# Graph attention on one core: scaling and rounding both halves of a group in one operation each

## The diff under test

The scaling of both halves of a group becomes one VectorE operation of 128x1024, with the PSUM bank read through a view that repeats it, and the rounding of both halves one ScalarE operation of 128x1024. The ring's places are laid out so that both halves can be written by one view; the semaphores uv32_ready and high_ready count groups and no longer halves. The low parts stay one operation for each half.

```diff
--- before.py
+++ after.py
@@ -106,8 +106,8 @@
         h_bound = sb("h_bound", [P, 1], f32)
         mean_h = sb("mean_h", [P, F], f32)
 
-        scaled_plus = sb("scaled_plus", [P, 2, 2 * R], f32)
-        both = sb("both", [P, 2, 2 * R], f32)
+        ring = sb("ring", [P, 2, 4 * R], f32)
+        scaled_plus, both = [ring[:, i, :].rearrange("p (i c) -> p i c", i=2) for i in range(2)]
         empty = sb("empty", [P, 2], f32)
         den = sb("den", [P, 2], f32)
         rden = sb("rden", [P, 2], f32)
@@ -142,11 +142,9 @@
         hn_t_low = uv_flat[:, low_start:low_start + N].bitcast(f32).rearrange("p (m n) -> p m n", n=NK * P)
         hn_t = [hn_t_low[:, m, :] for m in range(G // 2)] + [hn_t_high[:, m, :] for m in range(G // 2)]
         hn_t_parts = [t[:, GP * i:GP * (i + 1), :] for t in (hn_t_low, hn_t_high[:, :, :]) for i in range(2)]
-        ring2 = [t[:, :, :].rearrange("p i c -> p (i c)")[:, 0:NK * F].rearrange("p (k f) -> p k f", f=F)
-                 for t in (scaled_plus, both)]
-
-        uv32 = [[hn[:, 0, :, :], hn[:, 1, :, :]], [hn[:, 2, :, :], hn[:, 3, :, :]], ring2,
-                [uv_more[:, w, :, :] for w in range(2)]]
+        uv32 = [t.rearrange("p w (k f) -> p w k f", f=F) for t in (
+            hn[:, 0:2, :, :].rearrange("p w k f -> p w (k f)"), hn[:, 2:4, :, :].rearrange("p w k f -> p w (k f)"),
+            ring[:, :, 0:NK * F], uv_more[:, :, :, :].rearrange("p w k f -> p w (k f)"))]
         UVR = len(uv32)
         fallback, y, ymin, yexp, positive, xres, result = [
             hn[:, i // 2, 2 * (i % 2):2 * (i % 2) + 2, :] for i in range(7)]
@@ -334,7 +332,7 @@
 
             lo = uv[:, NK * gr:NK * gr + NK, UW * w + R:UW * w + R + F]
             hi = uv[:, NK * gr:NK * gr + NK, UW * w:UW * w + F]
-            return eng.tensor_tensor(lo, uv32[gr % UVR][w], hi, ALU.subtract)
+            return eng.tensor_tensor(lo, uv32[gr % UVR][:, w, :, :], hi, ALU.subtract)
 
 
         @block.sync
@@ -405,8 +403,8 @@
             for gr in range(G):
                 if gr % NT == 0:
                     den_lows(gr // NT)
+                pool.wait_ge(high_ready, gr + 1)
                 for w in range(1 if gr in LOW_DVE else 2):
-                    pool.wait_ge(high_ready, 2 * gr + w + 1)
                     low_part(pool, gr, w).then_inc(low_pool, 1)
             with pool.Fori(2, NI) as n:
                 for q in range(CH):
@@ -553,10 +551,9 @@
 
             def high_parts(gr):
 
-                for w in range(2):
-                    act.wait_ge(uv32_ready, 2 * gr + w + 1)
-                    act.activation(uv[:, NK * gr:NK * gr + NK, UW * w:UW * w + F],
-                                   uv32[gr % UVR][w], ACT.Copy).then_inc(high_ready, 1)
+                act.wait_ge(uv32_ready, gr + 1)
+                high = uv[:, NK * gr:NK * gr + NK, :].rearrange("p k (w c) -> p w k c", w=2)[:, :, :, 0:F]
+                act.activation(high, uv32[gr % UVR], ACT.Copy).then_inc(high_ready, 1)
 
             act.wait_ge(s2_turned_parts, XP)
             act.wait_ge(s2_step, 2)
@@ -888,15 +885,14 @@
                 if gr >= UVR:
                     dve.wait_ge(low_pool, lows_pool(gr - UVR))
                     dve.wait_ge(low_dve, lows_dve(gr - UVR))
-                h4 = work[gr % HB][:, :].rearrange("p (k f) -> p k f", k=NK)
-                for w in range(2):
-                    factor = bscaled[:, w, NK * gr:NK * gr + NK].rearrange("p (k o) -> p k o", o=1)\
-                        .to_broadcast([P, NK, F])
-                    dve.tensor_tensor(uv32[gr % UVR][w], h4, factor, ALU.mult).then_inc(uv32_ready, 1)
+                h4 = work[gr % HB][:, :].rearrange("p (o k f) -> p o k f", o=1, k=NK).to_broadcast([P, 2, NK, F])
+                factor = bscaled[:, :, NK * gr:NK * gr + NK].rearrange("p w (k o) -> p w k o", o=1)\
+                    .to_broadcast([P, 2, NK, F])
+                dve.tensor_tensor(uv32[gr % UVR], h4, factor, ALU.mult).then_inc(uv32_ready, 1)
 
             def low(gr):
 
-                dve.wait_ge(high_ready, 2 * gr + 2)
+                dve.wait_ge(high_ready, gr + 1)
                 low_part(dve, gr, 1).then_inc(low_dve, 1)
 
             codes(0, 0)
@@ -1028,7 +1024,7 @@
             def h_group(gr):
 
                 if gr >= HB:
-                    pe.wait_ge(uv32_ready, 2 * (gr - HB) + 2)
+                    pe.wait_ge(uv32_ready, gr - HB + 1)
                 for k in range(NK):
                     ins = pe.matmul(work[gr % HB][:, P * k:P * (k + 1)], hn_t[gr][:, P * k:P * (k + 1)],
                                     w_sb[:, :], start=True, stop=True)
```

## The computation

```python
h = max(layernorm(x), 0)                  # x: 8192 x 128
h = h @ W                                 # W: 128 x 128
s1 = h @ a[:128];  s2 = h @ a[128:]
e = leaky_relu(s1[:, None] + s2[None, :], 0.2)
attention = softmax(where(adj > 0, e, -9e15), axis=1)   # adj: 8192 x 8192, int32
return x + elu(attention @ h)
```

## Where the time went without the edit

| | |
|---|---|
| time of the profiled execution | 982.67 us |
| its span | 981.0 us |
| PE busy | 948.7 us (97%) |
| VectorE (DVE) busy | 870.5 us (89%) |
| ScalarE (ACT) busy | 640.3 us (65%) |
| GpSimd (POOL) busy | 718.9 us (73%) |
| chain that ended last: acc_plus L1074, acc_minus L1075 | 45% each |
| chain: POOL uv L337 | 2% |
| L895, the scaling of one half, 32 operations | median 0.67 us each |
| L558, the rounding of one half, 32 operations | median 0.63 us each |
| two roundings back to back (at 59.40 and at 72.62) | 1.13 and 1.14 us |
| L429, activation of 128x1024, float32 read | mean 1.137 us |
| L337 on GpSimd, operands in hn | median 1.167 us, longest 2.185 us |
| L759, edge of 128x4096, second of the set-up: start, length | 63.00, 2.28 us |
| L1074 and L1075, first start after the set-up | 100.95 us |

### One profiled run, no edit

The page is one execution under the profiler, slowest core; times in us unless marked ns, Lnnn a source line. Parts: engine busy times, 40 slices in busy tenths (PEclk is TensorE's granted clock), DMA queues, the critical chain, the costliest instruction groups (busy, mean ns, idle before and its releaser), DMA issues.

```text
span 981.0 us, 24297 instructions
## 1 busy us (share of the span) xinstructions
PE 948.7 (97%) x8473; PEld 832.5 (85%) x8597; DVE 870.5 (89%) x1184; ACT 640.3 (65%) x813; POOL 718.9 (73%) x1042
## 2 busy tenths in 40 slices
PE   4889899999999999999999999999999999999997
PEld 3467788888888888888888888888888888888886
DVE  7899988988998898889889988898899888988893
ACT  5987666776666667766666677666666766666670
POOL 5395888768777986877789768777886877778800
PEclk9999999999999999999999999999999999999999
DMA  7445998879888987988898879888977988898820
GB/s 255 181 185 216 353 346 301 292 270 350 296 303 304 341 296 287 332 305 290 309 344 297 294 252 365 300 297 315 342 291 279 317 326 290 298 335 309 303 94 16
DMA packets 92606, 281.44 MB, mean 287 GB/s; under 512 B 48432, under 2 KB 56752, under 8 KB 60848
## 3 DMA queue, kind: packets, MB, share of 16 engines
q0 software_dynamic: 76800, 251.84, 70.4%
q1 hardware_dynamic: 15792, 29.44, 8.2%
HBM read 276.89 MB, written 4.19 MB: 287 GB/s over the span
## 4 chain that ended last, share of the span: by engine, by line
PE 89%; DVE 3%; ACT 3%; POOL 2%; issue 1%; DMA 1%; SPq 0%; DVEq 0%; ACTq 0%
PE acc_plus L1074 45%; PE acc_minus L1075 45%; POOL uv L337 2%; ACT hn L473 1%; DMA uv<-in_x_dram 1%; DVE hn L895 0%; ACT uv L558 0%; DVE edge L772 0%; ACT code L429 0%; ACT uv L480 0%; DVE plus L792 0%; DVE uv L663 0%; SPq L279 0%; DVE code L782 0%; DVE uv L337 0%
## 5 line engine op out<-in xcount | busy, mean ns | idle before, releaser
L1074 PE MATMUL acc_plus<-uv,plus 128*128 128x258 f16 x4096 | 903.5, 273 | 9.6 <-POOL uv L337 6.2
L1075 PE MATMUL acc_minus<-uv,minus 128*128 128x258 f16 x4096 | 903.6, 273 | 0.0
L273 POOL DMA_DIRECT2D raw<-in_adj_dram x960 | 662.3, 710 | 178.7 <-DVE edge L772 134.4
L429 ACT ACTIVATE code<-s2row,s_now 128x1024 int8<-128x1024 f32 x480 | 508.6, 1137 | 63.9 <-DVE plus L792 62.9
L1074 PEld LDWEIGHTS acc_plus<-uv,plus 128*128 128x128 fp8e4 x4096 | 400.9, 98 | 58.2 <-POOL uv L337 8.7
L1075 PEld LDWEIGHTS acc_minus<-uv,minus 128*128 128x128 fp8e4 x4096 | 401.2, 98 | 48.4
L772 DVE TENSOR_SCALAR edge<-raw 128x4096 uint8<-128x4096 int32 x124 | 278.6, 2288 | 9.3 <-issue 9.2
L792 DVE STREAM_TRANSPOSE plus<-code 128x1024 uint32<-128x1024 uint32 x128 | 159.4, 1245 | 56.9 <-PE acc_minus L1075 52.0
L782 DVE SCALAR_TENSOR_TENSOR code<-code,edge 128x1024 uint32<-128x1024 uint32 x128 | 157.2, 1228 | 8.0
L459 ACT ACTIVATE hn<-hn 128x256 f32<-128x256 f32 x32 | 13.4, 417 | 206.9 <-DVE hn L836 206.9
L797 DVE TENSOR_SCALAR minus<-plus 128x1024 uint32<-128x1024 uint32 x128 | 90.4, 706 | 4.4
(11 more groups left out here) (117 smaller groups left out, 286.6 us busy)
## 6 DMA issues: line engine op xcount, KB each, us to landing
raw<-in_adj_dram POOLq DMA_DIRECT2D x960, 256.0 KB, 4.6
raw<-in_adj_dram SPq DMA_DIRECT2D x64, 128.0 KB
raw<-in_adj_dram SPq DMA_DIRECT2D x32, 256.0 KB
uv<-in_x_dram SPq DMA_DIRECT2D x16, 256.0 KB, 5.1
hn<-in_x_dram SPq DMA_DIRECT2D x32, 128.0 KB, 4.0
out_dram<-hn SPq DMA_DIRECT2D x32, 128.0 KB, 4.5
w_sb<-in_L_gnn_W_dram SPq DMA_DIRECT2D x1, 64.0 KB, 3.5
a_sb<-in_L_gnn_a_dram SPq DMA_DIRECT2D x2, 0.5 KB, 3.3
```

The costliest lines, as they stand in the source:

```text
L273: eng.dma_start(raw_rows[q][32 * g:32 * g + 32, s, :], adj_view[g, q // 2, 2 * (q % 2) + s, n, :, :, :]).then_inc(landed, 16)
L429: act.activation(code[:, slot, s * CC:(s + 1) * CC], s2row[:, h * CC:(h + 1) * CC], ACT.Sign, bias=bias).then_inc(signs_ready, 1)
L1074: pe.matmul(acc_plus[par][:, 0:2 * R], plus8[slot][:, gr % NT, k, :], uv[:, j, 0:2 * R], **ends)
L1075: ins = pe.matmul(acc_minus[par][:, 0:2 * R], minus8[slot][:, gr % NT, k, :], uv[:, j, UW:UW + 2 * R], **ends)
```

## A guess before measuring

PE, back to back from about 101 us, was taken to bound the kernel, so only the loop's start moves: 1.4 + 1.1 - 0.4 + 0.2 = 2.3 us, 2.1 after overlap, giving 984.8 us, range 982.8 to 986.2.

## Timing with the edit

Run time stayed within half a per cent, up by 0.4%.

The changed kernel took 986.77 us (median of 5 runs, 985.92 to 987.65); the kernel before, run beside it, 982.51 us (982.28 to 984.14). The ratio is 1.004, with a 95% interval of 1.003 to 1.0051: slower by 4.3 us. The forecast was 984.8 us, in a range up to 986.2.

The account below looks back on a forecast made before the run.

Parts of the forecast that it names:

- That PE's work bounds the kernel and only the start of the loop moves: From about 101 us to the end PE runs back to back, untouched; only how much later or earlier the loop starts counts.
- The merged scaling saves 0.06 us, the merged rounding nothing: Set-up: one scaling saves about 0.06 us per group, 1 us over 16 groups on VectorE; one rounding on ScalarE saves nothing.
- Latency of 1.0 us at group 1: Set-up, group 1: POOL waits for both halves, starting 1.0 us later; with work pushed behind the edge operation, 1.2 to 1.6.
- the collision named: Group 1: POOL's later start pushes more of its work behind VectorE's edge operation, where one operation took 3.23 instead of 1.17 us.
- 1.1 us at group 4: Set-up, group 4, where VectorE restarts after PE: POOL begins 1.0 us later, or 1.2 with the next edge operation.
- VectorE passes the delay on, less 0.4 us saved, plus 0.2: From 73.7 us VectorE is full and passes the delay on, less about 0.4 us saved, plus 0.2 for the last low part.
- The 0.2 us that the prediction took off for overlap: Whole set-up: a little taken off the summed delays for overlap, bringing 2.3 us down to 2.1.
- that the time moves only by as much as the loop starts later: From about 101 us to the end nothing is touched, so the kernel's time changes only by the loop's later start, 2.1 us.
- The prediction's way to the other side: Late POOL starts are absorbed, leaving VectorE's saved 1 us: about 981.8 us; faster by over 0.2% was given 7%.

## Looking back

### Why the prediction was right in direction and too small in size

**The main cause.** The change makes the kernel slower because it takes the overlap between the two halves of a group away where GpSimd stands idle and everything behind waits for it: groups 1 and 4 of the sixteen. With these two groups put back to half by half and the other fourteen left merged, the kernel took 982.25 us, level with 982.67 before; the full change took 986.77 for 982.51. With only these two merged it took 985.39 us for 982.67, so these two account for 2.7 of the 4.3 us in time, and in the traces for 2.8 of the 3.0 us by which the set-up grew. The new layout of the ring and the merged operations as such cost nothing that shows: the 95% interval of the kernel with fourteen merged groups runs from 1.3 us below the kernel before to 0.9 us above. That group 4 costs something is a difference of runs and a reading of traces; it was never merged alone.

**The forecast was 984.8 us, up to 986.2; the kernel took 986.77.** The sum gave 2.1 us more than before, measured were 4.3. Of the 2.2 us that it lacks, 0.9 lie in its terms for the set-up and 1.3 outside all of its terms.

**That PE's work bounds the kernel and only the start of the loop moves: right for the traces before and after.** In both, it is 874.32 us from the first sum of plus and minus, where the loop begins, to that of the last rows. Other executions do not all keep to it, as the last step shows.

**The merged scaling saves 0.06 us, the merged rounding nothing: nearly right.** Back to back, merged scalings start 1.13 us apart, for 1.20 us for a pair of halves; a merged rounding holds ScalarE 0.96 us, for 1.04 for a pair. The prediction missed these 0.08 us of ScalarE, because it priced the merged rounding by another activation of the same size. The savings are of the size foreseen: in the kernel with groups 1 and 4 split it is 0.48 us less than before from the first scaling to the first sum, and its median is 0.4 us lower, within its interval.

**Latency of 1.0 us at group 1, 1.2 to 1.6 us once work is pushed behind the edge operation (1.4 in the sum): right mechanism, mis-sized, and the collision named was the wrong one.** GpSimd started on group 1 0.83 us later, and by the end of group 2, for which PE and then VectorE wait, the delay was 1.82 us. The edge operation stopped one low part before and one after (3.23 us each time), so it added nothing. What was added is the 0.98 us by which group 2's last low part grew beside VectorE's code operation, 1.17 to 2.15 us; with that operation moved away it took 1.17 us again, and the delay behind group 2 was 0.82 us. With group 1 alone merged the kernel took 984.70 us for 982.48. That the 1.4 us lie near the 1.82 is luck as far as its second part goes: it was priced from an operation that cost nothing more.

**1.1 us at group 4: right size in the trace.** There it was 0.96 us in the full change, from 1.82 to 2.78 us. At the start of the loop groups 1 and 4 together cost 0.78 us more than group 1 alone, and in time 0.5 us more, each against its own kernel before.

**VectorE passes the delay on, less 0.4 us saved, plus 0.2: wrong by 0.4 us.** The delay grew by 0.2 us from group 4 to the loop, where the prediction had it shrink by 0.2. The savings are there, but VectorE's operations meet GpSimd's at other moments. Some came out even: the second edge operation of the set-up took 3.24 us instead of 2.28 and the third 2.28 instead of 3.25, one code operation 1.21 instead of 2.02 and the next 2.18 instead of 1.21. The two edge operations before the loop took 5.46 us instead of 4.48. The 0.2 us that the prediction took off for overlap did not come either.

**The step that failed most: that the time moves only by as much as the loop starts later.** The prediction put everything from 101 us on at nothing, because no instruction there is touched. The set-up's delay, counted from the first scaling, is 3.0 us; between medians it is 4.3. The same two numbers for every kernel, each against the kernel before:

| merged | later at the first sum, us | later in the median, us |
|---|---|---|
| all but groups 1 and 4 | -0.48 | -0.42 |
| scaling only, all groups | 1.18 | 1.44 |
| group 1 | 2.00 | 2.22 |
| groups 1 and 4 | 2.78 | 2.72 |
| rounding only, all groups | 2.77 | 4.06 |
| all groups (the change) | 2.97 | 4.26 |
| all groups, code operation moved | 2.15 | 4.14 |

In the first four rows the median follows the set-up to within 0.3 us; in the last three it lies 1.3 to 2.0 us above. Two sources of such a difference are known. One is ahead of the change: the first x landed 0.64 us later in the profiled execution of the changed kernel than in that of the kernel before. The other is shown in one execution, of the kernel with the rounding alone merged: TensorE ran at half clock for some 3.4 us after it had waited at the start of the loop, and the loop lasted 1.67 us longer (987.13 us in that execution). Whether such a stretch falls into the loop more often in the full change, and makes up the missing 1.3 us, was not shown: its profiled execution, 986.28 us, has none there. The kernel with the code operation moved ran at two levels 2 us apart, and of the 40 runs of the kernel before beside the experiments 8 took 984.2 to 985.2 us where most took 982 to 983, which fits. That part stays open.

The prediction's way to the other side, that the late starts are absorbed and only VectorE's saving is left, 981.8 us, did not occur.

### What to carry to other kernels

Merging two halves that a chain of engines handles in turn saves one start per engine and costs one half's time on every engine but the last; where the last engine stands idle and others wait for it, that is latency on the path. Of the 3.0 us by which the set-up grew here, the merged rounding alone brought 2.8 and the merged scaling alone 1.2. Merge where the consumer has a backlog or nothing waits for its later end, keep halves where it restarts from idle and the path runs through it: here 14 of 16 groups could be merged for nothing that shows, and two together could not. Before a delay is priced, look at what VectorE does in the stretch into which GpSimd's work moves.

### What the runs showed of the hardware

A low part on GpSimd (128x512, float32 from SBUF) takes 1.17 us alone, 3.22 to 3.23 us when an edge operation of VectorE has begun 0.1 to 0.5 us ahead of it, and 2.15 us when a code operation (1.36 us there) has begun 0.24 us ahead of it. In each of these cases it ended 1.02 or 1.03 us after VectorE's operation did. The other way round, an edge or code operation issued while a low part is in work takes up to 1.0 us longer (3.25 for 2.28, 2.18 for 1.21). The merged scaling, which reads PSUM and a small factor, is 1.18 to 1.23 us beside GpSimd's work as well as without. So in the edge and code operations these two engines took turns rather than slowed each other in part. The Trainium skill ("SBUF — State Buffer", section "SBUF: two separate sides") says that the two share one pair of ports as "an exclusive lock, not a bandwidth split", which a VectorE operation with two SBUF inputs takes only against a GpSimd operation that reads SBUF. By that rule the code operation, with code and edge as inputs, holds up a low part until it has ended, and the trace agrees: the low part took 0.98 us longer.

TensorE came back from a wait at the start of the loop at half clock in one trace (0.50 of 2.4 GHz, 104 to 107 us) and at full clock in the others. It had sat idle 2.23 us there, and 0.66 to 2.54 us in the others. The Trainium skill ("TensorE: Matmul & The Clock Gate", Part 1) says that the clock has two states and that activity releases the lower one; the traces agree in that only 1.2 and 2.4 GHz occur, and none of the runs shows what makes the difference between one execution and the next.
